# Two heads' maxima in one VectorE reduction over two PSUM banks, in a gated cross-attention and mixture-of-experts block

## The chip, the cores and the metric

The kernel runs on one core of a Trainium2 chip. The metric is device time in microseconds (us) of one execution. The kernel before takes 1121.79 us as the median of 3 runs (1114.77, 1121.79 and 1123.42).

## The reference, cut to what matters

32 sequences of 100 tokens, 256 wide, attend to 361 context vectors each, with 16 heads of 16 channels, and then pass a mixture of 16 experts. The change lies in the attention alone:

```python
q = (layernorm(x) @ Wq.T).reshape(B, LQ, H, DH)     # B 32, LQ 100, H 16, DH 16
k = (layernorm(ctx) @ Wk.T).reshape(B, LK, H, DH)   # LK 361
L = clip(einsum('bqhd,bkhd->bhqk', q, k) / 16, -10000, 10000)
A = softmax(L, axis=-1)          # needs max over the 361 keys, for each query and head
O = einsum('bhqk,bkhd->bqhd', A, v)
...                              # layernorm, gelu projection, gate, then the experts
```

## The kernel before, in words

**Stages.** A short set-up loads the weights and builds masks, the attention loop follows, and then the tokens are routed and the experts run. The attention loop is a software pipeline over batches: step t works on five batches at once (statistics of t + 3, projections of t + 2, the maxima of t + 1, the scores and the weighted sums of t, the output of t - 1). Full steps, in which all five are there, run from t = 1 to t = 28. Each engine has its own list of work for a step (a function `step`), written out by hand, and the engines meet only at semaphores. An engine runs its list in order, so whatever stands behind a wait waits too.

**The maxima.** The softmax of batch t + 1 needs the largest score of each query and head before the exponentials are taken, so its scores are computed twice. In step t, `scores_for_max` (lines 885 to 900) computes them a first time on TensorE, one head at a time: one bf16 matmul of line 899 writes 100 queries by 361 keys into a PSUM bank. The banks alternate: `mring[h % 2]`, heads 0, 2, 4, ... in one and 1, 3, 5, ... in the other. On VectorE `maximum` (lines 597 to 601) reduces that bank to a column of `mx`, 100 numbers. There are 16 heads, so 16 matmuls and 16 reductions a step, 512 of each in all. Before head h the tensor queue waits (line 892) until the reduction of head h - 2, which used the same bank, is done. So the matmul of one head may run while the head before it is still being reduced.

**What stands between two heads** on TensorE is the rest of the step (lines 993 to 1071). The sixteen heads are spread over it; after head 1 come the transposes of line 853 and line 971, after head 3 the query projection and a unit of scores, after head 5 the weighted sums of line 955, after head 7 weighted sums and a unit of scores, after head 9 a value projection, after head 11 a value projection and a transpose of the output (line 979), after head 13 the output projection (line 987). Nothing stands between head 15 of one step and head 0 of the next.

**VectorE's list** (lines 624 to 691) has the reductions strewn between other work: the copy of the sums (line 605, which begins each step), the affine of the queries (550), the negated maxima (586, 593), the division (611, 613), statistics (534, 536, 543, 620, 622), the low parts of queries (560) and of keys (572). On these inputs the reductions of heads 2 and 3 follow one another, and so do those of heads 9 to 15; heads 0, 1, 4, 5, 6, 7 and 8 each stand alone with other work on either side.

**After the maxima** of eight heads are in, `minus_max` and `spread_max` negate and spread them, TensorE transposes them (964), ScalarE copies them (777) and GpSimd writes them into rows of the low query block (446), from which the second computation of the scores, `score_unit`, subtracts them. ScalarE takes the exponentials (739) of each unit, and the weighted sums wait for these. The branch with `clips` is not taken on these inputs.

**Other banks.** Three banks form a ring for all projections and transposes, two hold the scores, and one the sums. With the two for the maxima the eight PSUM banks are all in use.

Of the kernel before, what the change touches and what calls it, by code (L numbers as in the profile page):

```python
# [4 lines left out]
F32 = mybir.dt.float32  # L5
# [4 lines left out]
X = mybir.AxisListType.X  # L10

B, LQ, LK, D = 32, 100, 361, 256
# [219 lines left out]
def attention(nc, ins, m):  # L232
# [10 lines left out]
    with ExitStack() as ctx:  # L243
# [3 lines left out]
        def several(n, name, shape, dt=F32):  # L247
            return [sb(f"{name}{s}", shape, dt) for s in range(n)]

        def pair(name, shape, dt=F32):  # L250
            return several(2, name, shape, dt)

        def sem(name):
            return ctx.enter_context(nc.semaphore(name))
# [24 lines left out]
        qbh = several(3, "q_block_hi", [128, KH, HH, LQ], BF16)  # L279
        qbl = several(3, "q_block_lo", [128, KH, HH, LQ], BF16)  # L280
        mx = pair("score_max", [LQ, H])
# [17 lines left out]

        scores = ctx.enter_context(nc.psum_tensor("scores", [128, 2, 512], F32))  # L300
        ring = [ctx.enter_context(nc.psum_tensor(f"ring{s}", [128, 512], F32)) for s in range(NR)]
        mring = [ctx.enter_context(nc.psum_tensor(f"max_ring{s}", [128, 512], F32)) for s in range(2)]
        ob = ctx.enter_context(nc.psum_tensor("sum_bank", [128, 512], F32))

        xg_zeroed = sem("xg_zeroed")
# [3 lines left out]
        norm_done = sem("norm_done")  # L309
        filled = [sem(f"ring_filled{s}") for s in range(NR)]  # L310
        emptied = [sem(f"ring_emptied{s}") for s in range(NR)]
        max_filled = [sem(f"max_ring_filled{s}") for s in range(2)]
        max_emptied = [sem(f"max_ring_emptied{s}") for s in range(2)]
        qh_done, qh_twice = sem("qh_done"), sem("qh_twice_done")
        qb_done = sem("q_block_done")
        kh_done = sem("kh_done")
# [29 lines left out]
        def wait_emptied(eng, name, b):  # L346
            i = place[name, b]
            eng.wait_ge(emptied[i % NR], i // NR + 1)
# [7 lines left out]
        def has(b):  # L356
            return 0 <= b < B
# [12 lines left out]
        with nc.Block() as block:  # L370
# [147 lines left out]
            def _(dve):  # L518
# [27 lines left out]
                def affine_x(b):  # L546
                    bank = bank_of("zT", b)
                    wait_filled(dve, "zT", b)
                    for k in range(KH):
                        last = nc.vector.tensor_scalar(qnT[:, k, :], bank[:, k * LQ:(k + 1) * LQ],  # L550
                                                       m.gb_pre[:, 0, k:k + 1], m.gb_pre[:, 1, k:k + 1],
                                                       ALU.mult, ALU.add)
                    last.then_inc(emptied_by("zT", b), 1)
# [23 lines left out]
                def clip(b, u):  # L577
                    dve.wait_ge(raw_done, 6 * b + u + 1)
                    bank = scores[0:KN[u % KT], :, 0:4 * LQ]
                    nc.vector.tensor_scalar(bank, bank, CLIP, -CLIP, ALU.min, ALU.max).then_inc(clipped, 1)  # L580

                def minus_max(b, k):
                    half = slice(HH * k, HH * (k + 1))
                    for i in range(2):
                        dve.wait_ge(max_emptied[i], 8 * b + 4 * k + 4)
                    nc.vector.tensor_scalar(mxn[b % 2][:, half], mx[b % 2][:, half], -1.0, CLIP, ALU.mult, ALU.min
                                            ).then_inc(max_clipped, 1)

                def spread_max(b, k):

                    half = slice(HH * k, HH * (k + 1))
                    dve.wait_ge(max_clipped, 2 * b + k + 1)
                    nc.vector.tensor_scalar(mneg[k][:, :].rearrange("p (o i) -> p o i", o=2)[:, :, 0:4],
                                            mxn[b % 2][:, half].rearrange("p (o i) -> p o i", o=2), -CLIP, None,
                                            ALU.max).then_inc(mneg_done, 1)

                def maximum(b, h):

                    dve.wait_ge(max_filled[h % 2], 8 * b + h // 2 + 1)
                    nc.vector.reduce_max(mx[b % 2][:, h ^ 4:(h ^ 4) + 1], mring[h % 2][0:LQ, 0:LK], axis=X  # L600
                                         ).then_inc(max_emptied[h % 2], 1)

                def take_sums(b):
                    dve.wait_ge(pv_done, 6 * b + 6)
                    nc.vector.tensor_copy(sums[:, :, :].rearrange("p g q -> p (g q)"), ob[:, 0:HG * LQ]
                                          ).then_inc(sums_taken, 1)
# [10 lines left out]
                def o_statistics(b):  # L617
                    s = b % 2
                    wait_emptied(dve, "OT", b)
                    nc.vector.bn_stats(ost[s][:, :], oraw[s][:, :]).then_inc(obn_done, 1)  # L620
                    after_wait(obn_done, b + 1)
                    nc.vector.bn_aggr(omv[s][:, :], ost[s][:, :]).then_inc(ostats_done, 1)

                def step(t, clips):
                    n, p, x, s, o = has(t + 3), has(t + 2), has(t + 1), has(t), has(t - 1)
                    clips = clips and s
                    if o:
                        take_sums(t - 1)
                    if p:
                        affine_x(t + 2)  # L630
                    if x:
                        maximum(t + 1, 0)
                    if s:
                        minus_max(t, 1)
                    if clips:
                        clip(t, 0)
                    if s:
                        spread_max(t, 1)
                    if x:
                        maximum(t + 1, 1)  # L640
                    if o:
                        divide(t - 1)
                    if x:
                        maximum(t + 1, 2)
                        maximum(t + 1, 3)
                    if o:
                        o_statistics(t - 1)
                    if n:
                        statistics(t + 3, [0, 1])
                    if clips:  # L650
                        clip(t, 1)
                    if x:
                        maximum(t + 1, 4)
                    if p:
                        q_low(t + 2)
                    if n:
                        statistics(t + 3, [2, 3])
                    if x:
                        maximum(t + 1, 5)
                    if n:  # L660
                        aggregate(t + 3)
                    if x:
                        maximum(t + 1, 6)
                    if p:
                        k_low(t + 2, 0)
                    if clips:
                        clip(t, 2)
                    if x:
                        maximum(t + 1, 7)
                        minus_max(t + 1, 0)  # L670
                    if clips:
                        clip(t, 3)
                    if x:
                        maximum(t + 1, 8)
                        spread_max(t + 1, 0)
                    if p:
                        k_low(t + 2, 1)
                    if x:
                        maximum(t + 1, 9)
                        maximum(t + 1, 10)  # L680
                    if clips:
                        clip(t, 4)
                    if x:
                        maximum(t + 1, 11)
                        maximum(t + 1, 12)
                    if clips:
                        clip(t, 5)
                    if x:
                        maximum(t + 1, 13)
                        maximum(t + 1, 14)  # L690
                        maximum(t + 1, 15)

                for k in range(KH):
                    last = nc.vector.memset(mneg[k][:, :], 0.0)
# [141 lines left out]
            def _(pe):  # L836
# [48 lines left out]
                def scores_for_max(b, h, clips):  # L885
                    k, j = h // HH, h % HH
                    if h == 0:
                        pe.wait_ge(qb_done, 2 * b + (2 if clips else 1))
                    if j == 0:
                        wait_emptied(pe, f"K{k}", b)  # L890
                    if 8 * b + h // 2:
                        pe.wait_ge(max_emptied[h % 2], 8 * b + h // 2)
                    bank = mring[h % 2][0:LQ, 0:LK]
                    keys = ks[b % 3][:, h // 4, :]
                    if clips:
                        nc.tensor.matmul(bank, qbl[b % 3][:, k, j, :], keys, start=True, stop=False)


                    nc.tensor.matmul(bank, qbh[b % 3][:, k, j, :], keys, start=not clips, stop=True  # L899
                                     ).then_inc(max_filled[h % 2], 1)  # L900

                def score_unit(b, u, clips):

# [965 lines left out]
```

## Time and profile before

| | |
|---|---|
| median of 3 runs (lowest, highest) | 1121.79 us (1114.77, 1123.42) |
| the profiled execution | 1112.89 us, of which its span is 1111.1 us |
| TensorE matmul (PE) busy | 1021.7 us, 92% |
| TensorE weight loads (PEld) busy | 684.7 us, 62% |
| VectorE (DVE) busy | 672.1 us, 60% |
| ScalarE (ACT) busy | 579.0 us, 52% |
| GpSimd (POOL) busy | 717.6 us, 65% |
| line 600, VectorE reductions (512) | 264.1 us busy, 527 ns each |
| line 899, TensorE matmuls for the maxima (512) | 164.4 us busy, 326 ns each |
| granted TensorE clock, mean over the span | 0.967 of 2.4 GHz |

The shares are averages over stages. The attention loop runs to about 672 us, and the rest is routing and experts, which the diff does not touch. Matmuls are pipelined: a record of 0.32 us is longer than the time from one start to the next, so records overlap, and starts tell more than durations.

### The profile page before, as it was taken

To read this page: it belongs to the slowest core of one execution; us is meant where nothing else is said; L and a number is where in the kernel's file an instruction comes from. 1 tells how busy PE (TensorE), PEld (TensorE's weight loads), DVE (VectorE), ACT (ScalarE), POOL (GpSimd) and SP (SyncE) were. 2 spreads that over 40 slices of the span, in tenths; PEclk is the share of its full clock that TensorE was granted. 3 is DMA by queue.
4 is the path that set the end of the run, shared out by engine and by line. 5 is a ranking of instruction groups with operands and counts; after the bars stand their busy time and mean duration, and the time that the engine had idled before them with its cause. 6 is when DMAs were issued, how large, how long until landed. Compare 5 with 4: busy or idle time off the path is not lost. (4 is left out here: it accounts for less than half of the span.)

```text
span 1111.1 us, 21136 instructions
## 1 busy us (share of the span) xinstructions
PE 1021.7 (92%) x7428; PEld 684.7 (62%) x7428; DVE 672.1 (60%) x1988; ACT 579.0 (52%) x1094; POOL 717.6 (65%) x999
## 2 busy tenths in 40 slices
PE   2799999999999999999999872899989999999994
PEld 1567767677777777677777641566645656655662
DVE  4687887878787877878787833788831212212221
ACT  0667676777777676767777533666511111111110
POOL 3568787887878787878878632355651565556555
PEclk8899999999999999999999995799999999999998
DMA  6211111121202111110211003022122444665622
GB/s 191 59 54 47 34 47 54 26 56 40 59 23 61 40 40 41 47 53 25 57 40 34 8 1 119 22 71 59 52 62 94 102 92 122 131 117 113 135 60 21
DMA packets 73183, 69.71 MB, mean 63 GB/s; under 512 B 29417, under 2 KB 64129, under 8 KB 73083
## 3 DMA queue, kind: packets, MB, share of 16 engines
q1 hardware_dynamic: 40928, 59.73, 19.1%
q0 software_dynamic: 30720, 7.92, 5.2%
q8 instruction: 59, 0.97, 0.4%
q10 hardware_dynamic: 1434, 0.75, 0.3%
q14 instruction: 42, 0.34, 0.1%
HBM read 43.02 MB, written 26.33 MB: 62 GB/s over the span
## 5 line engine op out<-in xcount | busy, mean ns | idle before, releaser
L600 DVE TENSOR_REDUCE score_max<-max_ring 100x1 f32<-100x361 f32 x512 | 264.1, 527 | 111.1 <-PE max_ring L899 104.2
L739 ACT ACTIVATE probs<-scores 120x800 f32<-120x800 f32 (+1 forms) x192 | 160.7, 837 | 56.5 <-PE scores L923 55.1
L446 POOL TENSOR_TENSOR q_block_lo<-minus_max_T,half_rows_bf 64x400 bf16<-64x400 bf16 x128 | 108.6, 848 | 92.9 <-ACT minus_max_T L777 85.5
L899 PE MATMUL max_ring<-k_hi_and_lo,q_block_hi 128*100 128x361 bf16 x512 | 164.4, 326 | 3.0 <-DVE score_max L600 2.7
L1627 POOL DMA_INDIRECT out<-y,output_row x64 | 126.7, 1980 | 26.1 <-issue 26.1
L1711 ACT ACTIVATE expert_silu<-gate_psum 128x500 f32<-128x500 f32 (+1 forms) x48 | 28.1, 586 | 209.9 <-PE up_psum L1664 209.9
L919 PE MATMUL scores<-q_block_hi,k_hi_and_lo 128*120 128x400 bf16 (+1 forms) x384 | 132.9, 346 | 0.0
L923 PE MATMUL scores<-q_block_lo,k_hi_and_ones 128*120 128x400 bf16 (+1 forms) x384 | 128.0, 333 | 0.0
L1741 DVE TENSOR_TENSOR hidden<-expert_silu,up_psum 128x500 f32<-128x500 f32 (+1 forms) x48 | 32.3, 674 | 154.7 <-ACT expert_silu L1711 154.7
L427 POOL TENSOR_TENSOR q_block_hi<-q_hi_twice,pairmask_bf 128x800 bf16<-128x800 bf16 x64 | 95.9, 1520 | 26.7 <-ACT q_hi_twice L724 26.7
L955 PE MATMUL sum_bank<-probs,v 120*32 120x100 f32 (+1 forms) x3072 | 106.0, 256 | 6.5 <-ACT probs L739 6.4
L1605 POOL TENSOR_TENSOR expert_carrier<-eps 1x1 f32<-1x1 f32 x94 | 34.7, 468 | 109.7 <-DVE y L1731 51.1
L955 PEld LDWEIGHTS sum_bank<-probs,v 120*32 120x32 f32 (+1 forms) x3072 | 63.4, 109 | 57.5 <-ACT probs L739 32.7
L879 PE MATMUL ring<-wv,ctx_over_std_T 128*120 128x256 f32 (+1 forms) x384 | 98.2, 379 | 0.1
L437 POOL TENSOR_TENSOR q_block_lo<-q_lo,headmask_bf 128x800 bf16<-128x800 bf16 x64 | 95.9, 1519 | 0.0
L1664 PE MATMUL gate_psum<-rows_T,expert_gate 128*128 128x500 f32 (+1 forms) x192 | 88.4, 582 | 0.8 <-ACT rows_T L1703 0.8
L864 PE MATMUL ring<-ctx_over_std_T,key_weight_centered 128*128 128x361 f32 x256 | 88.8, 470 | 0.0
L899 PEld LDWEIGHTS max_ring<-k_hi_and_lo,q_block_hi 128*100 128x100 bf16 x512 | 63.1, 123 | 41.5 <-issue 20.0
L1664 PE MATMUL up_psum<-rows_T,expert_up 128*128 128x500 f32 (+1 forms) x192 | 88.3, 582 | 0.0
L1679 PE MATMUL down_psum<-expert_down,hidden 128*125 128x256 f32 (+1 forms) x384 | 85.8, 379 | 1.4 <-issue 1.4
L1679 PEld LDWEIGHTS down_psum<-expert_down,hidden 128*125 128x125 f32 (+1 forms) x384 | 71.7, 187 | 19.5 <-issue 9.1
L572 DVE SCALAR_TENSOR_TENSOR k_hi_and_lo<-ring,key_offset,k_hi_and_lo 64x361 bf16<-64x361 f32 x128 | 76.1, 594 | 3.0
(200 smaller groups left out, 1921.9 us busy)
## 6 DMA issues: line engine op xcount, KB each, us to landing
ctx_raw<-in_ctx SPq DMA_DIRECT2D x32, 360.0 KB
expert_rows_weighted<-zeros SPq DMA_DIRECT2D x16, 503.9 KB
rows<-expert_rows_weighted SPq DMA_DIRECT2D x16, 503.9 KB
k_hi_and_ones<-k_hi_and_lo SPq DMA_DIRECT2D x64, 90.2 KB, 2.3
expert_gate<-in_w_gate SPq DMA_DIRECT2D x16, 352.0 KB, 5.9
expert_up<-in_w_up SPq DMA_DIRECT2D x16, 352.0 KB, 8.3
expert_down<-in_w_down SPq DMA_DIRECT2D x16, 256.0 KB, 2.8
x<-in_x SPq DMA_DIRECT2D x8, 400.0 KB
```

Of the source, the lines that this page charges most:

```text
L427: last = nc.gpsimd.tensor_tensor(qbh[b % 3][:, k, :, :].rearrange("p (c h) q -> p c h q", c=2), qd[:, k, :, :].unsqueeze(2).to_broadcast([ ...
L446: nc.gpsimd.tensor_tensor(qbl[b % 3][other, k, 4 * c:4 * c + 4, :], mT[other, :].unsqueeze(1).to_broadcast([64, 4, LQ]), m.half_b[other, : ...
L600: nc.vector.reduce_max(mx[b % 2][:, h ^ 4:(h ^ 4) + 1], mring[h % 2][0:LQ, 0:LK], axis=X).then_inc(max_emptied[h % 2], 1)
L739: nc.scalar.activation(probs[u % 2][0:KN[u % KT], :, :].rearrange("p (c h) q -> p c (h q)", c=2), scores[0:KN[u % KT], :, 0:4 * LQ], ACT.E ...
L879: last = nc.tensor.matmul(bank_of(name, b)[0:KN[t], at:at + D], cT[:, k, KOFF[t]:KOFF[t] + KN[t]], m.wv[:, k, :], start=k == 0, stop=k == ...
L899: nc.tensor.matmul(bank, qbh[b % 3][:, k, j, :], keys, start=not clips, stop=True).then_inc(max_filled[h % 2], 1)
L919: nc.tensor.matmul(banks[c], ks[w][:, 2 * k + c, keys], qbh[w][:, k, 4 * c:4 * c + 4, :], start=True, stop=clips)
L923: return nc.tensor.matmul(banks[c], k1[w][rows, 2 * k + c, keys], qbl[w][rows, k, 4 * c:4 * c + 4, :], start=False, stop=True, skip_group_ ...
L955: last = nc.tensor.matmul(ob[32 * g:32 * g + 32, group * LQ:(group + 1) * LQ], v[b % 3][0:KN[t], t, 4 * group + g, :], probs[u % 2][0:KN[t ...
L1627: nc.gpsimd.indirect_dma_start(out=out_rows, out_offset=bass.IndirectOffsetOnAxis(ap=at_f[s][:, t:t + 1], axis=0), in_=y[s][:, t, :], in_o ...
L1664: last = nc.tensor.matmul(bank[0:FN[f], 0:CAP], wt[:, k, 128 * f:128 * f + FN[f]], xT[s][:, k, :], start=k == 0, stop=k == KH - 1)
L1679: last = nc.tensor.matmul(dn[i][0:RN, j, :], hid[s][0:FN[f], f, t * RN:(t + 1) * RN], w[s][2][0:FN[f], f, :], start=f == 0, stop=f == NF - 1)
```

## The change

The two banks `mring[0]` and `mring[1]` become one tensor of two banks, `max_banks`. Two heads are reduced by one VectorE instruction, `maxima(b, i)`, that reads 100 x 2 x 361 numbers and writes two columns. There is one semaphore for filled and one for emptied in place of two each. The matmul of an odd head signals that the pair is filled. TensorE waits, ahead of every even head, until the reduction of the pair before is done; ahead of an odd head it does not wait. In VectorE's list each pair stands where the reduction of its second head stood, and the reduction of its first head is gone from its own place.

```diff
-        mring = [ctx.enter_context(nc.psum_tensor(f"max_ring{s}", [128, 512], F32)) for s in range(2)]
+        max_banks = ctx.enter_context(nc.psum_tensor("max_banks", [128, 2, 512], F32))
...
-                    for i in range(2):
-                        dve.wait_ge(max_emptied[i], 8 * b + 4 * k + 4)
+                    dve.wait_ge(max_emptied, 8 * b + 4 * k + 4)
...
-                def maximum(b, h):
-
-                    dve.wait_ge(max_filled[h % 2], 8 * b + h // 2 + 1)
-                    nc.vector.reduce_max(mx[b % 2][:, h ^ 4:(h ^ 4) + 1], mring[h % 2][0:LQ, 0:LK], axis=X
-                                         ).then_inc(max_emptied[h % 2], 1)
+                def maxima(b, i):
+
+                    at = (2 * i) ^ 4
+                    dve.wait_ge(max_filled, 8 * b + i + 1)
+                    nc.vector.reduce_max(mx[b % 2][:, at:at + 2], max_banks[0:LQ, :, 0:LK], axis=X
+                                         ).then_inc(max_emptied, 1)
...
                     if n:
                         statistics(t + 3, [0, 1])
...
-                    if x:
-                        maximum(t + 1, 4)
                     if p:
                         q_low(t + 2)
                     if n:
                         statistics(t + 3, [2, 3])
                     if x:
-                        maximum(t + 1, 5)
+                        maxima(t + 1, 2)
                     if n:
                         aggregate(t + 3)
-                    if x:
-                        maximum(t + 1, 6)
                     if p:
                         k_low(t + 2, 0)
...
                     if x:
-                        maximum(t + 1, 7)
+                        maxima(t + 1, 3)
                         minus_max(t + 1, 0)
...
                     if x:
-                        maximum(t + 1, 8)
                         spread_max(t + 1, 0)
                     if p:
                         k_low(t + 2, 1)
                     if x:
-                        maximum(t + 1, 9)
-                        maximum(t + 1, 10)
+                        maxima(t + 1, 4)
...
-                    if 8 * b + h // 2:
-                        pe.wait_ge(max_emptied[h % 2], 8 * b + h // 2)
-                    bank = mring[h % 2][0:LQ, 0:LK]
+                    if h % 2 == 0 and 8 * b + h // 2:
+                        pe.wait_ge(max_emptied, 8 * b + h // 2)
+                    bank = max_banks[0:LQ, h % 2, 0:LK]
...
-                    nc.tensor.matmul(bank, qbh[b % 3][:, k, j, :], keys, start=not clips, stop=True
-                                     ).then_inc(max_filled[h % 2], 1)
+                    last = nc.tensor.matmul(bank, qbh[b % 3][:, k, j, :], keys, start=not clips, stop=True)
+                    if h % 2:
+                        last.then_inc(max_filled, 1)
```

## Rows read from the trace of the kernel before

**Rows 1.** Busy time by engine in a 100 us stretch of the attention stage (columns first).
```profile
core 0: us, PE busy (x) PEld busy (x) DVE busy (x) ACT busy (x) POOL busy (x), PEclk, DMA share, GB/s
200.00:300.00 100.00, 100.00 (x967) 70.96 (x956) 80.22 (x224) 74.18 (x149) 80.80 (x120) 1.00 0.16 42
```

**Rows 2.** Waits by line, 100 to 600 us: total us, times, longest.
```profile
DVE score_max L600 <- PE max_ring L899: 83.4, 130, 0.9
...
PEld sum_bank L955 <- ACT probs L739: 19.7, 52, 0.4
...
PEld ring L964 <- issue: 9.7, 26, 0.4
```

**Rows 3.** The step's first VectorE copy, line 605: count, duration, first and last start.
```profile
L605 DVE COPY sums<-sum_bank x32: 564/564/574, 75.9 to 664.2; 128x400 f32<-128x400 f32 x32
```

**Rows 4.** TensorE timeline, line 899 alone, one step: start us, duration us, operation.
```profile
306.31 0.32 PE L899 MATMUL max_ring<-k_hi_and_lo,q_block_hi 128*100 128x361 bf16 x1
307.39 0.32 PE L899 MATMUL max_ring<-k_hi_and_lo,q_block_hi 128*100 128x361 bf16 x1
308.29 0.36 PE L899 MATMUL max_ring<-k_hi_and_lo,q_block_hi 128*100 128x361 bf16 x1
310.03 0.32 PE L899 MATMUL max_ring<-k_hi_and_lo,q_block_hi 128*100 128x361 bf16 x1
311.40 0.32 PE L899 MATMUL max_ring<-k_hi_and_lo,q_block_hi 128*100 128x361 bf16 x1
312.12 0.36 PE L899 MATMUL max_ring<-k_hi_and_lo,q_block_hi 128*100 128x361 bf16 x1
314.21 0.32 PE L899 MATMUL max_ring<-k_hi_and_lo,q_block_hi 128*100 128x361 bf16 x1
315.66 0.32 PE L899 MATMUL max_ring<-k_hi_and_lo,q_block_hi 128*100 128x361 bf16 x1
316.68 0.32 PE L899 MATMUL max_ring<-k_hi_and_lo,q_block_hi 128*100 128x361 bf16 x1
317.70 0.32 PE L899 MATMUL max_ring<-k_hi_and_lo,q_block_hi 128*100 128x361 bf16 x1
319.42 0.32 PE L899 MATMUL max_ring<-k_hi_and_lo,q_block_hi 128*100 128x361 bf16 x1
320.62 0.32 PE L899 MATMUL max_ring<-k_hi_and_lo,q_block_hi 128*100 128x361 bf16 x1
322.07 0.32 PE L899 MATMUL max_ring<-k_hi_and_lo,q_block_hi 128*100 128x361 bf16 x1
323.09 0.32 PE L899 MATMUL max_ring<-k_hi_and_lo,q_block_hi 128*100 128x361 bf16 x1
323.81 0.64 PE L899 MATMUL max_ring<-k_hi_and_lo,q_block_hi 128*100 128x361 bf16 x2
```

**Rows 5.** VectorE timeline of the same step: start us, duration us, operation.
```profile
309.37 0.42 DVE L620 BATCH_NORM_STATS2 o_stats<-o_raw 100x6 f32<-100x256 f32 x1
...
312.54 0.53 DVE L600 TENSOR_REDUCE score_max<-max_ring 100x1 f32<-100x361 f32 x1
...
315.06 0.53 DVE L600 TENSOR_REDUCE score_max<-max_ring 100x1 f32<-100x361 f32 x1
...
317.90 0.97 DVE L600 TENSOR_REDUCE score_max<-max_ring 100x1 f32<-100x361 f32 x2
...
322.42 0.53 DVE L600 TENSOR_REDUCE score_max<-max_ring 100x1 f32<-100x361 f32 x1 [0.92 <-PE max_ring L899]
```

**Rows 6.** VectorE, then TensorE, around a matmul that waits for a reduction.
```profile
641.87 0.53 DVE L600 TENSOR_REDUCE score_max<-max_ring 100x1 f32<-100x361 f32 x1 [1.45 <-PE max_ring L899]
...
642.46 0.36 PE L899 MATMUL max_ring<-k_hi_and_lo,q_block_hi 128*100 128x361 bf16 x1 [0.47 <-DVE score_max L600]
```

**Rows 7.** Busy time and granted clock by stretch, columns as in Rows 1.
```profile
40.00:44.00 4.00, 1.49 (x11) 0.88 (x9) 0.97 (x3) 3.11 (x8) 3.58 (x5) 1.00 0.49 113
...
654.00:658.00 4.00, 1.83 (x36) 1.11 (x36) 0.00 (x0) 2.03 (x3) 3.11 (x4) 1.00 0.02 6
658.00:662.00 4.00, 3.25 (x31) 2.27 (x27) 0.00 (x0) 1.06 (x2) 0.00 (x0) 0.74 0.00 0
```

More of the change, by code:

```diff
@@ L311, in attention @@
         emptied = [sem(f"ring_emptied{s}") for s in range(NR)]
-        max_filled = [sem(f"max_ring_filled{s}") for s in range(2)]
-        max_emptied = [sem(f"max_ring_emptied{s}") for s in range(2)]
+        max_filled, max_emptied = sem("max_banks_filled"), sem("max_banks_emptied")
         qh_done, qh_twice = sem("qh_done"), sem("qh_twice_done")
@@ L630, in step @@
                         affine_x(t + 2)
-                    if x:
-                        maximum(t + 1, 0)
                     if s:
@@ L639, in step @@
                     if x:
-                        maximum(t + 1, 1)
+                        maxima(t + 1, 0)
                     if o:
@@ L643, in step @@
                     if x:
-                        maximum(t + 1, 2)
-                        maximum(t + 1, 3)
+                        maxima(t + 1, 1)
                     if o:
@@ L658, in step @@
                     if x:
-                        maximum(t + 1, 5)
+                        maxima(t + 1, 2)
                     if n:
                         aggregate(t + 3)
-                    if x:
-                        maximum(t + 1, 6)
                     if p:
@@ L683, in step @@
                     if x:
-                        maximum(t + 1, 11)
-                        maximum(t + 1, 12)
+                        maxima(t + 1, 5)
                     if clips:
@@ L688, in step @@
                     if x:
-                        maximum(t + 1, 13)
-                        maximum(t + 1, 14)
-                        maximum(t + 1, 15)
+                        maxima(t + 1, 6)
+                        maxima(t + 1, 7)
                 for k in range(KH):
```

## The prediction

> **What bounds the kernel now.** I read the busy times by stretch first, then the waits, then one step of the timeline, engine by engine.
>
> In the attention stage TensorE is busy for 100 of 100 us, while VectorE has 80, ScalarE 74 and GpSimd 81 [rows 1]. Busy time of pipelined matmuls is modelled, so this alone shows no peak. The waits say the same from the other side: VectorE stands 83 us in 500 us at its reductions, for TensorE, and the largest wait on TensorE's side is 19.7 us of its weight loads, for exponentials [rows 2]. So TensorE's own list sets the pace of the loop. The copy that begins a step starts 32 times from 75.9 to 664.2 us, 19 us apart on average [rows 3]. The step that I follow is one in the middle: from its head 1 at 306.31 to heads 15 and 0 of the next step, the two in the record of 323.81 [rows 4]. From one head 1 to the next it lasts 19.13 us (head 15 at 323.81, head 0 some 0.32 later, and 1.31 for the work between head 0 and head 1).
>
> **The change, part by part.** The test at each even head is a loop from the odd matmul through the reduction back to TensorE, set against what TensorE has to do in between.
>
> *The loop.* A matmul's start to the start of its reduction: 322.42 - 322.07 = 0.35 us [rows 4, 5]. The reduction of 2 x 361 numbers is not in this trace. From below: a copy of 400 numbers takes 0.564 us [rows 3] against 0.53 for a reduction of 361, about 0.9 ns for each number, so that 361 more add some 0.34, giving 0.87. From above: two reductions in succession take 0.97 from first start to last end [rows 5], and two apart 1.06. I take 0.90, near the two in succession but without a second start. The end of a reduction to the matmul that waits for it: 642.46 - (641.87 + 0.53) = 0.06, and that matmul's record is 0.04 longer than one that didn't wait [rows 6, 4]; together 0.10. The loop is 0.35 + 0.90 + 0.10 = 1.35 us.
>
> *What lies in between*, from start to start [rows 4]: head 1 to 2 1.08, 3 to 4 1.74, 5 to 6 0.72, 7 to 8 1.45, 9 to 10 1.02, 11 to 12 1.20, 13 to 14 1.02, and 15 to the next 0 0.32. Now these gaps cost nothing, since the bank of the next even head was read while the odd head ran. With one pair of banks TensorE stalls for 1.35 less the gap, where that is positive: 0.27, 0, 0.63, 0, 0.33, 0.15, 0.33 and 1.03. The sum is 2.74 us a step, with VectorE free each time.
>
> *VectorE isn't free twice.* Before pair 2 (heads 4 and 5) it has the statistics and the low queries: 309.37 to 312.54 is 3.17 us, less 0.44 for the reduction of head 4 that goes (the second of two starts 0.97 - 0.53 = 0.44 after the first), so 2.73 [rows 5]. Pair 1 starts 0.35 after head 3 and holds VectorE for 0.81 (0.90 less the 0.09 by which the next one overlaps), so pair 2 can start 3.89 after head 3. Head 5 runs 3.11 after head 3 and would let it start at 3.46 [rows 4]. It is 0.43 late, and the stall at head 6 is 1.06. Before pair 4 stand the negated maxima and the low keys: from the end of a reduction, 315.59, to 317.90 is 2.31, less 0.44 for head 8's, so 1.87 [rows 5]. Pair 3 ends 1.25 after head 7, pair 4 starts at 3.12 at the earliest, and head 9 would allow 2.47 + 0.35 = 2.82. That is 0.30 more, 0.63 at head 10. The sum is 3.47.
>
> *What a stall takes over.* The weight load of the transposed maxima (line 964) is idle for 9.7 us in 26 times now, 0.37 a step, by no releaser that the profile sees [rows 2]; it stands behind head 10, and I take it for a wait for the low keys' bank, which will be long free behind the stall there. With smaller slack at the weighted sums, where the exponentials get the time of the stall ahead of them, I take back 0.3 (between 0 and 1.1, which is this wait and 19.7 / 26 = 0.76 for the exponentials). Net: 3.2 us a step, from 19.1 to 22.3.
>
> *What is queued behind the new waits.* TensorE runs in order, so all behind an even head waits with it: at head 0 the transposes of the next batch and the first unit of scores, at head 6 and head 10 a unit of scores, the projection of keys, the weighted sums. ScalarE's exponentials and GpSimd's blocks wait for those in turn. These engines have 26 and 19 us in 100 to spare [rows 1], and no queue of theirs becomes the longer one.
>
> *VectorE's saving* is 16 x 0.44 = 7.0 against 8 x 0.81 = 6.5 us of its time a step, 0.5 us. I cost it at nothing: VectorE waits 83.4 / 26 = 3.2 us a step for TensorE [rows 2], which covers it. The waits that go ahead of eight odd heads also count nothing: they are met before TensorE comes to them now.
>
> *The sum.* 28 full steps at 3.2 make 90 us. Four part steps (the first two and last two with maxima) have fewer fillers but also waits of their own: between 1.5 and 3.2 each, I take 2.5, which makes 10. Together +100 us. The profiled execution lasted 1112.9 (span 1111.1), the lowest of the four known; it would become 1213. The median of the three runs is 9 higher, and the mean of all four is 1118. I predict **1218 us**, about 9% slower. The case's own range is 1195 to 1240.
>
> **The rivals.**
>
> *Smaller: other waits give way.* If all of the 1.1 us of waits above are absorbed, a step costs 2.35 more, 28 x 2.35 + 8 = 74, and the time is 1192. For it: the two rows of waits [rows 2]. Against it: they are waits of the weight load, which runs ahead, with matmuls still in flight, and TensorE shows no idle time [rows 1]. Chance 0.12.
>
> *Larger: the joined reduction costs as much as two apart*, 1.06 us. Each of six stalls grows by 0.16 and the lateness at pairs 2 and 4 once more: 3.2 + 6 x 0.16 + 2 x 0.16 = 4.5 less some overlap, 4.2 a step. 32 x 4.2 makes 134, so 1252. This would be the case in which the change doesn't join anything but the waits. Against it: per-number time from the two rows above. Chance 0.10.
>
> *The clock falls.* The granted clock was 0.74 from 658 to 662 us, after a stretch of 4 us in which matmuls were busy for 1.83, and 1.00 from 40 to 44 us although they were busy for only 1.49 [rows 7]. The new step has 19.1 of 22.3 us of work, far denser than either, so I keep the clock at 2.4 GHz. If the stage did run at a mean of 0.74, 19.13 would become 25.9, and with the stalls a step costs 9.9 more: 30 x 9.9 = 297, or 1415 us. Chance 0.04. The Trainium skill, page "TensorE: Matmul & The Clock Gate", section "A second HAM failure mode: psum-queue depth-cycling", describes this: short idle times between groups of matmuls, while banks are cycled, that make the clock go up and down between its two levels. By that rule the sum would be this rival's and not mine. The row of 40 to 44 us speaks against it.
>
> *Faster: VectorE's time is what counts.* If TensorE's matmuls were held up by VectorE's list all along, the 0.5 us saved would come off every step: 1118 - 16 = 1102. The point from which it decides is a loop below the gap, 1.35 against 0.32 to 1.74: that holds at heads 4 and 8 only. At head 0 even a reduction of no length would be late (0.45 against 0.32). Chance 0.02.
>
> **How the numbers follow.** The forecast has 0.70, the rivals 0.12, 0.10, 0.04 and 0.02, and 0.02 is left for something within 1%, should more waits be slack than the trace shows. The range from 1180 to 1256 holds the forecast, nearly all of the smaller case and most of the larger one, and leaves out the clock and the two mild ends. Slower by over 1% (about what runs of this kernel can tell from no change): 0.95. Within 1%: 0.03. Faster: 0.02.
>
> **What would show it.** In the changed profile a step should last 22.3 us, with 256 reductions of about 0.90 us, and TensorE waiting for line 600's successor at heads 0, 2, 6, 10, 12 and 14, with the longest waits at 0 and 6 (about 1 us each) and none at 4 and 8. Matmuls should be busy about 86 in 100 us at a granted clock of 1.00, and all after the attention loop should last as before. The forecast is wrong if the reduction takes over 1 us, if the waits stand at other heads, if waits for the exponentials shrink by as much as the new ones grow, or if the clock shows less than 1.00 in the loop.

## The result and the profile after

The changed kernel takes 1220.75 us (median of 4 runs, 1218.85 to 1221.61), the kernel before 1118.28 us (4 runs, 1113.36 to 1123.42). The ratio is 1.0935, with a 95% interval from 1.0896 to 1.0975: 9% slower. The profiled execution lasted 1220.85 us, with a span of 1219.0 us, against 1112.89 and 1111.1 before.

First the page of the changed kernel: the line of busy times, and its two costliest groups, in which the second number is the mean of one in ns and the last the idle time of the engine ahead of them and what ended most of it.

```profile
PE 1044.6 (86%) x7428; PEld 688.9 (57%) x7428; DVE 657.1 (54%) x1732; ACT 579.1 (48%) x1094; POOL 717.6 (59%) x999
...
L599 DVE TENSOR_REDUCE score_max<-max_banks 100x2 f32<-100x722 f32 x256 | 232.8, 909 | 226.0 <-PE max_banks L887 223.7
L887 PE MATMUL max_banks<-k_hi_and_lo,q_block_hi 128*100 128x361 bf16 x512 | 171.7, 337 | 93.8 <-DVE score_max L599 88.8
```

Line 599 is the joined reduction, line 887 the matmul that was line 899. VectorE does less work than before, 657 us in place of 672, and waits more. The new fact is the end of the last line: TensorE now stands 88.8 us at this matmul for the reduction. The same matmul in the kernel before, where the waits were on VectorE's side [rows 2], stood 2.7 us:

```profile
L899 PE MATMUL max_ring<-k_hi_and_lo,q_block_hi 128*100 128x361 bf16 x512 | 164.4, 326 | 3.0 <-DVE score_max L600 2.7
```

Next the stretch from 200 to 300 us of the changed kernel, with the columns of [rows 1].

```profile
200.00:300.00 100.00, 87.78 (x828) 60.38 (x827) 67.92 (x165) 63.58 (x127) 69.13 (x103) 1.00 0.12 34
```

Matmuls are busy for 88 us in place of 100, every other engine has fallen with them, and the granted clock is 1.00 of 2.4 GHz, as before. So the same work is done, with holes in it. The timeline of TensorE shows where; this is line 887 alone over one step, from head 0 at 332.42 to head 15 at 353.33.

```profile
332.42 0.33 PE L887 MATMUL max_banks<-k_hi_and_lo,q_block_hi 128*100 128x361 bf16 x1 [1.09 <-DVE score_max L599]
333.74 0.32 PE L887 MATMUL max_banks<-k_hi_and_lo,q_block_hi 128*100 128x361 bf16 x1
335.06 0.36 PE L887 MATMUL max_banks<-k_hi_and_lo,q_block_hi 128*100 128x361 bf16 x1 [0.25 <-DVE score_max L599]
335.95 0.36 PE L887 MATMUL max_banks<-k_hi_and_lo,q_block_hi 128*100 128x361 bf16 x1
337.68 0.32 PE L887 MATMUL max_banks<-k_hi_and_lo,q_block_hi 128*100 128x361 bf16 x1
339.06 0.32 PE L887 MATMUL max_banks<-k_hi_and_lo,q_block_hi 128*100 128x361 bf16 x1
340.86 0.36 PE L887 MATMUL max_banks<-k_hi_and_lo,q_block_hi 128*100 128x361 bf16 x1 [1.01 <-DVE score_max L599]
342.95 0.32 PE L887 MATMUL max_banks<-k_hi_and_lo,q_block_hi 128*100 128x361 bf16 x1
344.40 0.32 PE L887 MATMUL max_banks<-k_hi_and_lo,q_block_hi 128*100 128x361 bf16 x1
345.42 0.32 PE L887 MATMUL max_banks<-k_hi_and_lo,q_block_hi 128*100 128x361 bf16 x1
346.85 0.36 PE L887 MATMUL max_banks<-k_hi_and_lo,q_block_hi 128*100 128x361 bf16 x1 [0.26 <-DVE score_max L599]
348.43 0.32 PE L887 MATMUL max_banks<-k_hi_and_lo,q_block_hi 128*100 128x361 bf16 x1
349.75 0.36 PE L887 MATMUL max_banks<-k_hi_and_lo,q_block_hi 128*100 128x361 bf16 x1
351.25 0.32 PE L887 MATMUL max_banks<-k_hi_and_lo,q_block_hi 128*100 128x361 bf16 x1
352.57 0.36 PE L887 MATMUL max_banks<-k_hi_and_lo,q_block_hi 128*100 128x361 bf16 x1
353.33 0.36 PE L887 MATMUL max_banks<-k_hi_and_lo,q_block_hi 128*100 128x361 bf16 x1
```

Read each odd head against the even one behind it, and take away the gap of [rows 4]. Head 1 to 2 is 1.32 us (+0.24), 3 to 4 1.73 (none), 5 to 6 1.80 (+1.08), 7 to 8 1.45 (none), 9 to 10 1.43 (+0.41), 11 to 12 1.32 (+0.12), 13 to 14 1.32 (+0.30); 15 to the next 0, from the step ahead (330.96 to 332.42), 1.46 (+1.14). The sum is 3.29 us a step. The brackets give the idle time that the record itself shows, which is less, since matmuls still in flight count as busy. Two places, head 0 and head 6, carry two thirds.

### The profile page after: what moved, and what is told of

The parts are those of the page before. It is cut to its first block and busy times, and to the rows that moved or that the text cites. A ratio compares the mean times of both kernels' runs of the same rounds, so it can differ in the third digit from the quotient of the medians.

```text
span 1219.0 us, 20816 instructions
## 1 busy us (share of the span) xinstructions
PE 1044.6 (86%) x7428; PEld 688.9 (57%) x7428; DVE 657.1 (54%) x1732; ACT 579.1 (48%) x1094; POOL 717.6 (59%) x999
## 5 line engine op out<-in xcount | busy, mean ns | idle before, releaser
L599 DVE TENSOR_REDUCE score_max<-max_banks 100x2 f32<-100x722 f32 x256 | 232.8, 909 | 226.0 <-PE max_banks L887 223.7
L887 PE MATMUL max_banks<-k_hi_and_lo,q_block_hi 128*100 128x361 bf16 x512 | 171.7, 337 | 93.8 <-DVE score_max L599 88.8
L887 PEld LDWEIGHTS max_banks<-k_hi_and_lo,q_block_hi 128*100 128x100 bf16 x512 | 63.1, 124 | 174.2 <-DVE score_max L599 106.2
L719 ACT ACTIVATE k_hi_and_lo<-ring,key_offset 64x361 bf16<-64x361 f32 x128 | 71.0, 554 | 16.2 <-PE ring L852 14.5
```

Of the source, the lines that this page charges most:

```text
L599: nc.vector.reduce_max(mx[b % 2][:, at:at + 2], max_banks[0:LQ, :, 0:LK], axis=X).then_inc(max_emptied, 1)
L887: last = nc.tensor.matmul(bank, qbh[b % 3][:, k, j, :], keys, start=not clips, stop=True)
```

## The experiments

Two theories were set against each other. The first is that of the forecast: with one pair of banks TensorE must wait for a loop (matmul, reduction, release) that is longer than the work between an odd head and the next even one, and VectorE's order makes it longer at some places. The rival: the joined instruction itself is what costs, or the waits have a price of their own that no order removes. Each run of this section was timed against the kernel before; its medians in these runs were 1114.4 to 1114.9 us. "Step" is the time between two copies of line 605 (604 in the changed kernel) in the middle of the loop: 19.13 us before, 22.35 us with the change. The timelines of TensorE below show the matmuls for the maxima alone.

### The wait alone

```diff
-                    if 8 * b + h // 2:
-                        pe.wait_ge(max_emptied[h % 2], 8 * b + h // 2)
+                    if h % 2 == 0 and 8 * b + h // 2:
+                        for i in range(2):
+                            pe.wait_ge(max_emptied[i], 8 * b + h // 2)
```

> The kernel before with one edit: TensorE waits at every even head for the reductions of both heads of the pair before, and at no odd head. The 512 single reductions and VectorE's order stay. Theory (one set of banks): the loop at an even head is 0.35 + 0.53 + 0.10 = 0.98 us when VectorE is free. Stalls a step: 0.66 at head 0, 0.08 at head 2, 0.76 at head 6 (the reduction of head 5 comes late, behind statistics and low queries), 0.81 at head 10 (head 9's comes late, behind low keys), none elsewhere; 2.3 less 0.3 that other waits give back, 2.0 a step over 30 steps: about 1178 us, between 1165 and 1190. Rival (the joined instruction is what costs, by holding VectorE 0.9 us at a time): no joined instruction here, so about 1118 us, within 1%.

Measured: 1205.04 us, a ratio of 1.0804 (1.0765 to 1.0842), and a step of 21.80 us. So the wait, with not one instruction joined, brings most of the loss (90 us, against 106 for the change on the same base), and the rival that the joined instruction is what costs falls. The size was missed, and the time lies outside the expected range: 2.67 us a step in place of 2.0. Its timeline shows the two places, TensorE's heads 5, 6, 9 and 10:

```profile
309.43 0.32 PE L900 MATMUL max_ring<-k_hi_and_lo,q_block_hi 128*100 128x361 bf16 x1
311.09 0.33 PE L900 MATMUL max_ring<-k_hi_and_lo,q_block_hi 128*100 128x361 bf16 x1 [0.86 <-DVE score_max L600]
...
315.62 0.32 PE L900 MATMUL max_ring<-k_hi_and_lo,q_block_hi 128*100 128x361 bf16 x1
317.70 0.33 PE L900 MATMUL max_ring<-k_hi_and_lo,q_block_hi 128*100 128x361 bf16 x1 [0.90 <-DVE score_max L600]
```

and VectorE's timeline in the same run the reductions of heads 5, 8 and 9, with the low keys between:

```profile
310.41 0.53 DVE L600 TENSOR_REDUCE score_max<-max_ring 100x1 f32<-100x361 f32 x1
...
314.95 0.53 DVE L600 TENSOR_REDUCE score_max<-max_ring 100x1 f32<-100x361 f32 x1 [0.64 <-PE max_ring L900]
315.40 0.35 DVE L593 TENSOR_SCALAR minus_max_spread<-minus_max 100x8 f32<-100x8 f32 x1
315.79 1.20 DVE L572 SCALAR_TENSOR_TENSOR k_hi_and_lo<-ring,key_offset,k_hi_and_lo 64x361 bf16<-64x361 f32 x2
317.02 0.53 DVE L600 TENSOR_REDUCE score_max<-max_ring 100x1 f32<-100x361 f32 x1
```

Head 5's reduction starts 0.98 us after its matmul, and head 9's 1.40 after it, behind a reduction of head 8 for which VectorE had to wait. Each matmul follows 0.15 us after the end of that reduction, where I had 0.10. I had these reductions some 0.15 and 0.2 us earlier, and gave 0.3 back for other waits, of which some 0.15 came. With the old order, the second bank of a pair is what comes late.

### Pair 2 earlier on VectorE

```diff
-                    if n:
-                        statistics(t + 3, [2, 3])
                     if x:
                         maxima(t + 1, 2)
+                    if n:
+                        statistics(t + 3, [2, 3])
```

> The changed kernel, with the reduction of pair 2 (heads 4 and 5) moved in VectorE's list from behind the second half of the statistics (two instructions, 0.78 us) to ahead of them. Theory (VectorE's lateness adds 0.4 us to the stall at head 6): the stall there falls from 1.01 to about 0.6 us, no other stall grows, 29 steps x 0.4 = 12 us less than the changed kernel: about 1209 us. Rival (the stalls are the bare loop, lateness plays no part, or the time comes back at head 10): 1221 us, within 4.

Measured: 1206.28 us, ratio 1.0819 (1.08 to 1.0837), step 21.85 us, 0.50 less than the changed kernel. TensorE's heads 5 and 6, then 9 and 10:

```profile
332.01 0.32 PE L887 MATMUL max_banks<-k_hi_and_lo,q_block_hi 128*100 128x361 bf16 x1
333.33 0.36 PE L887 MATMUL max_banks<-k_hi_and_lo,q_block_hi 128*100 128x361 bf16 x1 [0.52 <-DVE score_max L599]
...
338.04 0.32 PE L887 MATMUL max_banks<-k_hi_and_lo,q_block_hi 128*100 128x361 bf16 x1
339.36 0.36 PE L887 MATMUL max_banks<-k_hi_and_lo,q_block_hi 128*100 128x361 bf16 x1
```

From 5 to 6 it is now 1.32 us, the same as at heads 2, 12 and 14: the bare loop. VectorE's lateness was 0.48 of the stall there. From 9 to 10 it is also 1.32, a tenth of a microsecond below the changed kernel, but the stretch from 8 to 9 grew from 1.02 to 1.17 (head 8 starts at 336.87 here). So one other stretch did grow, against the expectation; why it did is not shown.

### Head 15 earlier on TensorE

```diff
-                    if s:
-                        weighted(t, 5)
                     if x:
                         scores_for_max(t + 1, 15, clips)
+                    if s:
+                        weighted(t, 5)
```

> The changed kernel, with the matmul of head 15 moved in TensorE's list ahead of the last weighted sums (line 944), so that these stand between head 15 and head 0 of the next step. Theory (stall = 1.35 less the gap): the gap from 15 to 0 grows from 0.32 to about 0.75, the stall at head 0 falls from 1.09 to about 0.65, 30 steps x 0.43 = 13 us less: about 1208 us. Rival (the time is bound by VectorE or by the weighted sums that wait for exponentials, so a stall that is moved returns elsewhere): 1221 us, within 4.

Measured: 1205.12 us, ratio 1.0792 (1.075 to 1.0834), step 21.73 us. Heads 14 and 15 together, then head 0 of the next step:

```profile
348.19 0.51 PE L887 MATMUL max_banks<-k_hi_and_lo,q_block_hi 128*100 128x361 bf16 x2
349.79 0.33 PE L887 MATMUL max_banks<-k_hi_and_lo,q_block_hi 128*100 128x361 bf16 x1 [0.61 <-DVE score_max L599]
```

The idle time ahead of head 0 fell from 1.09 to 0.61 us, and nothing took its place. The step gained 0.62, somewhat more than the 0.43 of the sum: heads 14 and 15 started 0.76 apart, and are now at most 0.19 apart (two records within 0.51), so head 15 moved by almost 0.6.

### Both moves

The two diffs above in one kernel.

> The changed kernel with two moves at once: pair 2's reduction ahead of the second statistics, and head 15's matmul ahead of the last weighted sums. Theory (the stalls are separate terms of a sum): the savings of the two single moves, about 14 and 16 us, add to about 30: 1191 us, between 1186 and 1196. Rival (the two moves free the same time, another engine being next in line): no better than the better one alone, about 1205 us.

Measured: 1188.91 us, ratio 1.067 (1.0622 to 1.0718), step 21.25 us. The step is 1.10 us below the changed kernel's, where the single moves gave 0.50 and 0.62. These two stalls are separate terms of a sum, and down to this step no other engine is next in line.

### Half the length

```diff
-                    nc.vector.reduce_max(mx[b % 2][:, at:at + 2], max_banks[0:LQ, :, 0:LK], axis=X
+                    nc.vector.reduce_max(mx[b % 2][:, at:at + 2], max_banks[0:LQ, :, 0:LK // 2], axis=X
```

> The changed kernel, but each joined reduction reads only the first 180 of the 361 keys of each head, 360 numbers in place of 722: the maxima are taken over half the keys. Waits, signals and order stay. Theory (the length of the loop is the price): the reduction falls from 0.91 to about 0.53 us, the loop to 0.98; stalls of 0.66 at head 0 and 0.3 at head 6 are left, 1.0 less 0.3, so 0.7 a step in place of 3.2: about 1140 us, between 1130 and 1152. Rival (each wait of TensorE for VectorE has a price of its own, whatever the length): about 1221 us, at most 10 less.

Measured: 1135.97 us, ratio 1.0185 (1.016 to 1.021), step 19.89 us, 0.76 above the kernel before where 0.7 was expected. The group of the reduction in this run, then TensorE's heads 5 and 6, and 15 and the next 0:

```profile
L599 DVE TENSOR_REDUCE score_max<-max_banks 100x2 f32<-100x360 f32 x256 | 136.4, 533 | 222.3 <-PE max_banks L887 221.2
```

```profile
343.42 0.32 PE L887 MATMUL max_banks<-k_hi_and_lo,q_block_hi 128*100 128x361 bf16 x1
344.49 0.36 PE L887 MATMUL max_banks<-k_hi_and_lo,q_block_hi 128*100 128x361 bf16 x1 [0.28 <-DVE score_max L599]
...
356.00 0.36 PE L887 MATMUL max_banks<-k_hi_and_lo,q_block_hi 128*100 128x361 bf16 x1
357.07 0.33 PE L887 MATMUL max_banks<-k_hi_and_lo,q_block_hi 128*100 128x361 bf16 x1 [0.72 <-DVE score_max L599]
```

All waits are there as before; only the loop is shorter, by 0.38 us. All six stalls shrank (heads 0 and 6) or went (heads 2, 10, 12 and 14), and four fifths of the loss with them. It is the length of the loop that is paid, not the wait.

### The pairs spread over the step, joined and single

On TensorE the two matmuls of a pair stand together, with other work moved between the pairs:

```diff
+                    if p:
+                        transpose_x(t + 2)
+                        transpose_ctx("nT0", t + 2, norm[t % 2], 0)
+                    if s:
+                        score_unit(t, 0, clips)
+                    pair_of_heads(0)
+                    ...       # nT1, OT, transposed maxima, weighted 0
+                    pair_of_heads(1)
+                    ...       # Q, unit 1
+                    pair_of_heads(2)
+                    ...       # K0, weighted 1
+                    pair_of_heads(3)
+                    ...       # unit 2, K1
+                    pair_of_heads(4)
+                    ...       # weighted 2, unit 3, first of V
+                    pair_of_heads(5)
+                    ...       # second of V, weighted 3, transposed maxima, unit 4
+                    pair_of_heads(6)
+                    ...       # third of V, oT, weighted 4, unit 5
+                    pair_of_heads(7)
+                    ...       # OP, weighted 5
```

On VectorE pair 2 goes ahead of the low queries, pair 3 behind the second statistics, and pairs 4 and 5 ahead of and behind both low keys.

> The changed kernel with new places for the maxima: on TensorE the two matmuls of a pair stand together, and between one pair and the next stands work of 1.5 to 2.5 us (by the starts of the step in the trace of the kernel before), above the loop of 1.36 us at all eight places; on VectorE the joined reductions stand so that each can start in time (pair 3 behind the second statistics, pairs 4 and 5 around the low keys). The transposed maxima of the first eight heads go behind the fourth weighted sums. Theory (all of the loss is loop less gap): no stall of weight is left, a step is 19.1 to 19.5 us, the time within 1.5% of the kernel before, 1110 to 1130 us. Rival (the joined instruction or one set of banks costs in itself, wherever the pairs stand): most of the 9% stays, over 1180 us.

> The same new places as in the run of pairs spread over the step, but with the kernel before's two separate banks, single reductions (two in succession where the joined one stood) and a wait for each head's own bank. Theory: also without stalls of weight, 1110 to 1130 us, and within 0.5% of the joined form, since VectorE's 0.5 us a step is not on the path. Rival (VectorE's time counts once the order is good): the joined form is faster than this one by 0.5 us x 30 = 15 us.

Measured, joined: 1105.06 us, ratio 0.9906 (0.9878 to 0.9934), step 18.82 us. Single, with two banks of their own: 1105.98 us, ratio 0.9916 (0.9885 to 0.9947), step 18.89 us. Both came out below the expected 1110 us, and the joined form's step below 19.1. Here are the stretch from 200 to 300 us of the joined form, the largest wait of TensorE's side for VectorE that is left in it from 100 to 600 us, and the group of the matmuls for the maxima over the whole run:

```profile
200.00:300.00 100.00, 100.00 (x962) 71.78 (x961) 81.95 (x190) 74.80 (x150) 82.49 (x120) 1.00 0.15 41
```

```profile
PEld ring L868 <- DVE k_hi_and_lo L571: 8.0, 26, 0.3
```

```profile
L888 PE MATMUL max_banks<-k_hi_and_lo,q_block_hi 128*100 128x361 bf16 x512 | 124.1, 325 | 2.7 <-DVE score_max L599 2.6
```

The joined instruction and the one pair of banks are the same as in the change. With enough work between the pairs the whole 9% is gone, TensorE's matmuls stand 2.6 us for the reduction in the whole run in place of 88.8, and the kernel is 0.9% faster than before. But the single form is as fast: their intervals lie over each other. So what is gained comes from the new places, and the joining gives nothing that can be measured, at no cost either.

### Where the last percent comes from

```diff
                         scores_for_max(t + 1, 10, clips)
-                        transpose_max(t + 1, 0)
                     if s:
                         weighted(t, 3)
+                    if x:
+                        transpose_max(t + 1, 0)
+                    if s:
                         score_unit(t, 4, clips)
```

> The kernel before with one move on TensorE: the transpose of the first eight heads' maxima goes from directly behind head 10 to behind the weighted sums that follow it. It asks whether the 0.31 us a step by which the spread pairs beat the kernel before are the idle time ahead of this transpose. If they are all of it: 18.8 us a step, about 0.8% faster. If only the idle time between head 10 and the transpose is saved (0.31 less the 0.15 that a matmul of 361 columns takes): 0.15 a step x 30 = 5 us, 0.4% faster. If it is none of it: no change within 0.2%.

Measured (this edit on the kernel before): 1110.52 us, ratio 0.9971 (0.9957 to 0.9985), step 18.95 us, 0.18 less. That is the middle case: somewhat more than half of the 0.31 us. Where the rest of it comes from was not separated.

The second try began from the joined, spread form:

```diff
-                    if x:
-                        maxima(t + 1, 4)
                     if p:
                         k_low(t + 2, 0)
+                    if x:
+                        maxima(t + 1, 4)
```

> The spread pairs with one move on VectorE: the first low keys go ahead of the joined reduction of pair 4. In the spread pairs the second value projection starts 0.43 us after head 11's pair in place of 0.31, and I take that for a wait for the bank that the low keys free. If so: 0.1 to 0.25 us a step less, 3 to 7 us, so 1098 to 1102 us. Rival (pair 4's reduction then comes too late for pair 5, which stalls by as much): 1105 us or more.

Measured: 1114.92 us, ratio 1.0004 (0.9987 to 1.0021), step 19.20 us, so 0.38 lost, not gained. The second value projection did come closer behind head 11's pair (0.35 us after it in place of 0.43), but the rival held, as the matmuls of pair 5 show:

```profile
321.65 0.51 PE L888 MATMUL max_banks<-k_hi_and_lo,q_block_hi 128*100 128x361 bf16 x2 [0.40 <-DVE score_max L599]
```

One reduction moved behind 1.2 us of other work brought a stall back at once: in this form the joined reduction of pair 4 has to come in time.

## Why the prediction was right, and where its terms were off

- **What bounds the kernel.** TensorE's own list does: the stalls that were put into it came out one for one in the time, and moving work between the pairs took them out again.
- **The loop.** The forecast had 0.35 + 0.90 + 0.10 = 1.35 us. The reduction took 0.909, and the bare loop from odd to even start is 1.32 us at heads 2, 12 and 14, because the matmul follows 0.05 after the end of the reduction and not 0.10 (at head 2 the reduction runs from 334.10 to 335.01, and the matmul starts at 335.06). At head 0 it is 1.46: VectorE's row there starts 0.40 after head 15 and the matmul 0.14 after its end.

```profile
353.73 0.91 DVE L599 TENSOR_REDUCE score_max<-max_banks 100x2 f32<-100x722 f32 x1 [1.22 <-PE max_banks L887]
...
354.78 0.33 PE L887 MATMUL max_banks<-k_hi_and_lo,q_block_hi 128*100 128x361 bf16 x1 [1.09 <-DVE score_max L599]
```

  Why these two are longer at head 0 is not shown. The rival of a reduction at the price of two apart (1.06) falls.
- **The stalls.** Forecast 0.27, 0, 1.06, 0, 0.63, 0.15, 0.33 and 1.03 at heads 2, 4, 6, 8, 10, 12, 14 and 0; found 0.24, 0, 1.08, 0, 0.41, 0.12, 0.30 and 1.14.
- **VectorE's lateness** at head 6 was 0.43 in the forecast, and pair 2's move took 0.48 out. At head 10 the step was mis-sized: I had 0.30 on top of the loop, and it was 0.11. VectorE's rows after the change, pairs 3 and 4:

```profile
343.30 0.91 DVE L599 TENSOR_REDUCE score_max<-max_banks 100x2 f32<-100x722 f32 x1 [0.96 <-PE max_banks L887]
...
345.89 0.91 DVE L599 TENSOR_REDUCE score_max<-max_banks 100x2 f32<-100x722 f32 x1
```

  From the end of pair 3 (344.21) to the start of pair 4 it is 1.68 us, where I had 1.87 from a stretch that also held waits of the old order [rows 5].
- **What a stall takes over** was to be 0.3 us a step. The stretch from head 10 to 11 fell from 1.72 to 1.58, and two others grew by some 0.05 and 0.04, so the net is nearer 0.05. The weight loads' waits for the exponentials did fall, from 19.7 to 9.3 us in 500, but of the stretches between the heads only this one got shorter, so most of these waits were slack, and the smaller rival falls. This miss (0.25 too much taken back) and the one at head 10 (0.22 too much put in) cancel: that the step came out at 22.35 against 22.3 is in part luck.
- **The part steps** were mis-sized. The span grew by 107.9 us. 28 full steps at 3.22 make 90, as forecast, and 18 are left where 10 were put. The first and last copy after the change:

```profile
L604 DVE COPY sums<-sum_bank x32: 562/565/574, 85.2 to 771.4; 128x400 f32<-128x400 f32 x32
```

  Against [rows 3] the first starts 9.3 us later, so the first two part steps alone cost 9.3, and not 5; by the copies, the last two steps with maxima took 4.6 and 3.2 us more than before, and the step behind them 1.5 less. The forecast knew that these steps have fewer fillers between the heads, and priced that too low: in the first of them heads 12 and 13, and then 14 and 15, start side by side (records of two at 60.30 and 61.81). After the last copy the span goes on for 447.6 us, as before (446.9): nothing outside the loop moved.
- **The time.** 1218 was forecast on a base of 1118, and 1220.75 came on a base of 1118.28. The growth was forecast as 100 us; between the profiled executions it was 108, and against the medians of the later runs of the kernel before (1114.4 to 1114.9) it is 106. So the sum was 6 to 8 us short, mostly by the part steps, and a base that lay some 4 us high made up for part of it, which is luck.
- **VectorE's saving counts nothing:** the joined and the single form in the spread order show it, 1105.06 and 1105.98 us. The Trainium skill, page "Perfetto Trace Analysis", section "Optimizing Scalar/DVE Operations", says that grouping into larger operations "can improve throughput if the engine is saturated". The trace agrees as far as it goes: two reductions of 0.53 became one of 0.91, and with VectorE at 80 of 100 us busy [rows 1], not saturated, nothing came of it. What the same saving is worth on a saturated VectorE, no run here shows.
- **The clock** stayed at 2.4 GHz in the loop: the granted clock is 1.00 in each 100 us from 100 to 700 us, with idle times of 1.1 and 1.0 us in each step. By the section of the Trainium skill that the forecast weighed (page "TensorE: Matmul & The Clock Gate", section "A second HAM failure mode: psum-queue depth-cycling"), frequent short idle times between groups of matmuls make the clock go up and down. The trace differs here: the clock did not move, and the measurement decides.

## What to carry to other kernels

Where one buffer is handed back and forth, write the loop (producer's end to consumer's start, the consumer, and the release) beside the producer's work between one hand-over and the next; each place where the loop is longer is a stall, and here the stalls added up. Joining two small instructions on an engine with time to spare gained nothing, but it made two buffers into one and so took the overlap away, until the producer's work was put between the pairs. Then look at the consumer's queue too: an instruction that stands behind other work lengthens the loop by just as much (0.48 us at head 6), and may be cheaper to move than the producer's.

## What the runs showed of the hardware

A VectorE reduction of 2 x 180 numbers from two PSUM banks took 533 ns, hardly more than one of 361 from one bank (527 ns, the 512 of the kernel before), and one of 2 x 361 took 909 ns. So in these runs a second bank and a second output column cost next to nothing, and each further number about 1.04 ns ((909 - 533) / 362).
